# One shared-expert chunk ahead of the expert tiles and seven behind them, summed into the shared buffer, with the last normalisation on ScalarE

## The chip, the cores and the metric

The kernel runs on one core of a Trainium2 chip. The metric is the device time of one execution in microseconds. The profile comes from one more execution, whose own time stands beside its span below. TensorE (PE) multiplies and transposes, VectorE (DVE) and ScalarE (ACT) compute element by element, GpSimd (POOL) masks, adds and issues the indirect DMAs, SyncE (SP) issues the direct DMAs.

## What is computed

Four layers on 4096 tokens of 128 numbers, each with a layer norm ahead, one behind, and a residual addition. The first three are an attention with 16 heads over 1024 tokens a sequence, a block with a small attention and eight experts, and a causal attention. The fourth is the layer that the change is about:

```python
topk_idx, topk_w = _gate(x, gate_w, gate_bias)          # 4 of 16 experts a token
combine_w = (jax.nn.one_hot(topk_idx, E, dtype=x.dtype) * topk_w[..., None]).sum(1)
g = jnp.einsum('th,eih->tei', x, gate_proj)
u = jnp.einsum('th,eih->tei', x, up_proj)
act = jax.nn.silu(g) * u
y = jnp.einsum('tei,ehi,te->th', act, down_proj, combine_w)
sg = x @ shared_gate_w.T                                # shared expert, 352 wide
su = x @ shared_up_w.T
y = y + jax.nn.silu(sg) * su @ shared_down_w.T
...
x = x + _layernorm(moe(_layernorm(x)))                  # the outer line, shortened
```

## The kernel before

The tokens lie in 32 token tiles of 128, 8 chunks of 512 (four tiles) and 4 batches of 1024 (two chunks). At build time `order()` writes one list, `ORDER`, of steps; every engine walks that list and does its own part of each step, with semaphores between engines. The attention's score blocks ("ticks") form the backbone, and other work is filled in from a background queue: a step is due some units after the steps it names, and `spread_of` says how many units it keeps VectorE and POOL taken for the planner.

The fourth layer runs so. Routing on VectorE (steps G, I, J, H, K) picks four experts a token and computes the row that each of a token's four copies gets in a buffer in DRAM, `expert_rows`, sorted by expert; the last step of I casts these row numbers (`IDX`, L1413). Step U (L774, POOL) scatters the normalised rows there by an indirect DMA, 32 for a batch. The rows are then worked off in 158 expert tiles of 128 rows of one expert, 79 for each of two shares (batches 0 and 1; batches 2 and 3): T0 loads 128 rows (SP, L692; the first load of a share waits for all of its scatters), T1 transposes (PE L1083), T2 multiplies by gate and up (L1089), ACT takes Silu (L911), DVE multiplies (L1657), T3 transposes (L1096, copied at L1663), T4 multiplies by the down weights (L1106, copied at L917) and SP stores the rows back (L696). Six row buffers let loads run ahead. SP loads the experts' down weights (L681, 1408 KB) when the first "up" step comes.

The shared expert runs in "up" and "down" steps, three to a chunk: two products for gate and up (L1046, L1047), Silu (L899), gate×up on DVE (L1674), and down (L1066). A chunk's sum goes to SBUF (Y0, ACT L923), is transposed (Y1, PE L944) and copied by DVE into `YSH` (L1684), which lies in the memory called VG. `SHARED` says which chunks come ahead of the expert tiles and which behind.

When a share's tiles are stored, POOL gathers them (step A, L785): 16 indirect DMAs for a chunk, into one of two buffers (in PR and WT). Step Y2 then weighs and sums on DVE. Its part 0 is one piece: sixteen operations (L1697) that form YN = weight × gathered row + YN, the first of four from YSH. Its parts 0 to 3 also hold the statistics of the norm (L1247 to L1267), part 4 normalises (L1273, L1274), part 5 adds to X (L1705) and SP stores the chunk (L700).

While the last attention still runs, POOL also masks the diagonal blocks (L765), which the products (L1024) wait for, and adds finished chunks to X (L805).

The piece that is cut up by the change:

```python
if k == 0 and m == 1:
    ...
    for q in range(CT):
        t = c * CT + q
        v.wait_ge(gathered[c % 2][q], 16 * CHOSEN * (c // 2 + 1))
        for n in range(CHOSEN):
            step_done(v.scalar_tensor_tensor(YN[:, q, :], GA[c % 2][:, q, n, :], WK[:, t, n:n + 1],
                                             YN[:, q, :] if n else YSH[:, t, :], ALU.mult, ALU.add))
```

## Time and profile before

| what | us |
|---|---|
| median of 3 runs (lowest to highest) | 2076.36 (2072.25 to 2076.36) |
| the profiled execution | 2082.88 |
| its span in the trace | 2081.1 |
| PE busy | 1754.2 (84%) |
| ACT busy | 1485.5 (71%) |
| DVE busy | 916.4 (44%) |
| POOL busy | 568.1 (27%) |

The shares are averages over stages with different limits: until about 1620 us the attentions and the first expert layer run, with ScalarE and TensorE both near full; the expert layer is the last 460 us. A time in the trace counts from the start of the span. In the rows of a timeline stand the start, the duration, engine, line, operation, destination, source, shapes, the count of instructions in the row, and in brackets the idle time before it with what ended it. The stage table lists busy time and instructions for PE, PEld (weight loads), DVE, ACT and POOL. "Clock" is the granted clock of TensorE as a share of its upper level, 2.4 GHz; 0.50 is the lower one, 1.2 GHz.

### The profile page before, as it was taken

To read this page: it belongs to the slowest core of one execution; us is meant where nothing else is said; L and a number is where in the kernel's file an instruction comes from. 1 tells how busy PE (TensorE), PEld (TensorE's weight loads), DVE (VectorE), ACT (ScalarE), POOL (GpSimd) and SP (SyncE) were. 2 spreads that over 40 slices of the span, in tenths; PEclk is the share of its full clock that TensorE was granted. 3 is DMA by queue.
4 is the path that set the end of the run, shared out by engine and by line. 5 is a ranking of instruction groups with operands and counts; after the bars stand their busy time and mean duration, and the time that the engine had idled before them with its cause. 6 is when DMAs were issued, how large, how long until landed. Compare 5 with 4: busy or idle time off the path is not lost.

```text
span 2081.1 us, 34546 instructions
## 1 busy us (share of the span) xinstructions
PE 1754.2 (84%) x11590; PEld 646.3 (31%) x11590; DVE 916.4 (44%) x3060; ACT 1485.5 (71%) x1735; POOL 568.1 (27%) x683
## 2 busy tenths in 40 slices
PE   4898988889888888888999997788889789987870
PEld 1222222122212221121343443222323356665630
DVE  4244343223301101010477786456666556456546
ACT  3998999999999999999544445788879234433320
POOL 2231222212100000000013232442752536265065
PEclk9999999999999999999999997999999989998995
DMA  4544454444311010100003122331341223343212
GB/s 108 170 133 137 133 182 133 140 173 133 128 28 31 25 32 24 32 24 16 1 19 108 41 81 72 123 114 47 117 162 47 61 81 114 102 120 102 71 51 58
DMA packets 145236, 180.69 MB, mean 87 GB/s; under 512 B 18971, under 2 KB 118683, under 8 KB 139163
## 3 DMA queue, kind: packets, MB, share of 16 engines
q1 hardware_dynamic: 130771, 116.93, 19.4%
q0 software_dynamic: 14240, 60.84, 8.2%
q8 instruction: 132, 2.16, 0.4%
q14 instruction: 93, 0.76, 0.1%
HBM read 79.27 MB, written 98.44 MB: 85 GB/s over the span
## 4 chain that ended last, share of the span: by engine, by line
PE 44%; ACT 25%; issue 13%; DVE 12%; POOL 4%; DMA 1%; DVEq 0%; SPq 0%; POOLq 0%; ACTq 0%
ACT PR L830 23%; PE PS L1024 11%; PE PS L1089 6%; PE PS L1066 5%; PE PS L1004 5%; PE PS L1038 4%; PE PS L1106 3%; PE PS L944 2%; PE PS L1154 2%; PE PS L1096 2%; POOL PR L785 1%; POOL WT L785 1%; DVE YN L1697 1%; DVE PR L1672 1%; DVE YN L1274 1%
## 5 line engine op out<-in xcount | busy, mean ns | idle before, releaser
L830 ACT ACTIVATE PR<-PS 128x1536 f32<-128x1536 f32 (+1 forms) x972 | 1195.5, 1408 | 82.4 <-PE PS L1004 81.4
L1024 PE MATMUL PS<-PR,VG 128*32 128x512 f32 (+3 forms) x5632 | 717.1, 588 | 31.2 <-POOL PR L765 17.0
L1004 PE MATMUL PS<-QG,KG 32*128 32x512 bf16 (+4 forms) x2816 | 376.3, 377 | 124.6 <-ACT PR L830 104.6
L1004 PEld LDWEIGHTS PS<-QG,KG 32*128 32x128 bf16 (+1 forms) x2816 | 95.2, 92 | 668.4 <-ACT PR L830 548.8
L1321 DVE COPY OSB<-PS 128x512 f32<-128x512 f32 x32 | 22.1, 691 | 440.5 <-PE PS L1024 440.4
L1024 PEld LDWEIGHTS PS<-PR,VG 128*32 128x32 f32 x5632 | 118.2, 109 | 218.1 <-issue 185.0
L721 POOL MEMSET VG<- 128x1024 f32 x37 | 35.1, 950 | 516.8 <-PE PS L1024 516.8
L1066 PE MATMUL PS<-PR,MW 128*128 128x512 f32 x304 | 159.0, 607 | 16.9 <-DVE PR L1672 15.5
L897 ACT ACTIVATE PR<-PS,b 128x512 f32<-128x512 f32 x128 | 87.4, 686 | 114.8 <-PE PS L1038 114.7
L746 POOL TENSOR_TENSOR SQ<-QKF 128x512 bf16<-128x512 f32 (+1 forms) x22 | 29.7, 1351 | 446.8 <-issue 217.2
L1089 PE MATMUL PS<-MW,KG 128*128 x316 | 138.3, 520 | 12.9 <-DVE KG L1657 3.7
L774 POOL DMA_INDIRECT expert_rows<-WT,IDX x128 | 125.4, 979 | 72.0 <-DVE IDX L1413 36.3
L1038 PE MATMUL PS<-MT,MW 128*128 128x512 f32 x256 | 131.7, 597 | 1.1 <-DVE OSB L1321 1.1
L1672 DVE TENSOR_TENSOR PR<-PR,WT 128x512 f32<-128x512 f32 x128 | 97.8, 769 | 69.4 <-ACT PR L897 66.7
L765 POOL TENSOR_SCALAR_AFFINE_SELECT PR<-PR 128x512 f32<-128x512 f32 x128 | 80.2, 647 | 149.9 <-ACT PR L830 149.6
L911 ACT ACTIVATE KG<-PS 128x176 f32<-128x176 f32 x158 | 50.1, 317 | 89.5 <-PE PS L1089 89.5
L917 ACT ACTIVATE KG<-PS 128x128 f32<-128x128 f32 x158 | 43.8, 277 | 90.0 <-PE PS L1106 88.6
L1657 DVE TENSOR_TENSOR KG<-KG,PS 128x176 f32<-128x176 f32 x158 | 53.3, 337 | 119.7 <-ACT KG L911 118.4
L1106 PE MATMUL PS<-PR,KG 88*128 x632 | 102.0, 286 | 0.7 <-ACT KG L917 0.6
L785 POOL DMA_INDIRECT PR<-expert_rows,IDX x64 | 62.5, 977 | 134.7 <-DMA expert_rows<-KG 116.4
L1106 PEld LDWEIGHTS PS<-PR,KG 88*128 88x128 f32 x632 | 87.0, 200 | 4.3 <-issue 4.1
L1066 PEld LDWEIGHTS PS<-PR,MW 128*128 128x128 f32 x304 | 57.2, 193 | 93.3 <-issue 62.8
(213 smaller groups left out, 1856.1 us busy)
## 6 DMA issues: line engine op xcount, KB each, us to landing
expert_rows<-WT POOLq DMA_DIRECT2D x42, 1024.0 KB, 5.6
KG<-k_rows SPq DMA_DIRECT2D x64, 256.0 KB, 3.2
KG<-k_rows SPq DMA_DIRECT2D x32, 512.0 KB, 3.9
KG<-expert_rows SPq DMA_DIRECT2D x158, 64.0 KB
expert_rows<-KG SPq DMA_DIRECT2D x158, 64.0 KB
QG<-q_rows SPq DMA_DIRECT2D x64, 128.0 KB, 3.4
QG<-q_rows SPq DMA_DIRECT2D x32, 256.0 KB, 4.9
q_rows<-PT SPq DMA_DIRECT2D x16, 192.0 KB, 2.8
```

The lines of the kernel that those rows point to most:

```text
L765: last = pool.affine_select(area, area, pattern=[[0, QH], [1, P]], base=0, channel_multiplier=-1, compare_op=ALU.is_ge, fill=0.0)
L774: pool.indirect_dma_start(XS[SHARE_OF[b]][:, :], bass.IndirectOffsetOnAxis(IDX[:, t, k:k + 1], 0), XN3[:, t, :], None)\
L785: pool.indirect_dma_start(GA[c % 2][:, q, k, :], None, XS[p][:, :], bass.IndirectOffsetOnAxis(IDX[:, t, k:k + 1], 0))\
L830: act.activation(PR[:, at:at + n, :], PS[:, bank:bank + n, :], ACT.Exp, scale=LAYERS[a].scale).then_inc(exped, 1)
L897: act.activation(h, PS[:, i % 4, :], ACT.Gelu, bias=w["b1"][:, j:j + 1]).then_inc(act_done[0], 1)
L1004: last = pe.matmul(PS[:, slot(e) + n, col:col + CHUNK - off], KG[k][r0:r0 + rows, h // L.hps, kt * P:(kt + 1) * P], QG[k][r0:r0 + rows, h ...
L1024: last = pe.matmul(PS[32 * h:32 * h + 32, ACC, off:CHUNK], VG[:, v, kt, h, :], PR[:, (TB.at[u] + h) % RINGS[a], col:col + CHUNK - off], st ...
L1038: last = pe.matmul(PS[:, i % 4, :], experts0["w1"][:, col], x_t, start=True, stop=True)
L1066: pe.matmul(PS[:, acc, :], down[:, j, :], HB[:, i % HRING[m], :], start=(j == 0 and m == 1), stop=(j == NT[m] - 1)).then_inc(down_done[m], 1)
L1089: pe.matmul(PS[:, 2 + j % 2, 0:2 * I1], XTT[j % 2], MW[:, bass.ds(expert_of[j] * (2 * I1), 2 * I1)], start=True, stop=True).then_inc(gu_do ...
L1106: last = pe.matmul(PS[:, 6, 0:P], HT[j % 2][:, h * P:(h + 1) * P], DOWN[:, bass.ds(expert_of[j] * (2 * P) + h * P, P)], start=(h == 0), st ...
L1672: v.tensor_tensor(h, h, WT[:, tokens(c)], ALU.mult).then_inc(hidden, 1)
```

## The change

- `SHARED` is cut at chunk 1 instead of 4: three shared iterations run ahead of the expert tiles and 21 behind.
- Weighing becomes a step of its own, Z, for each token tile: four operations that write into `YSH`. For chunks 1 to 6 (`SHARED_LAST`) the gathered rows come first: the first of the four is a multiplication (`tensor_scalar`, without YSH), and the chunk's shared output is added onto YSH later (Y1). For chunks 0 and 7 YSH holds the shared output before.
- Y2 of this layer keeps statistics and the addition, on YSH in place. Its part 4 is a small shift (−mean × rstd) on DVE; ACT normalises, one ACTIVATE for each token tile. Y2 of chunks 1 to 7 comes after the tiles.
- Batch 1's scatters no longer wait for the last tick, and a scatter counts 4 units on POOL instead of 5. Routing steps of batch 2 stand first in the queue; the router's product of chunk 6 comes after the first tile. In the second shared part the background queue is looked at three times an iteration instead of once.

```diff
--- before.py
+++ after.py
...
-SHARED = ((0, 4), (4, CHUNKS))
+SHARED = ((0, 1), (1, CHUNKS))
+SHARED_LAST = range(1, CHUNKS - 1)
...
-           "L": 2, "G": 5, "B": 4, "T": 4, "Y1": 4, "I": 8, "J": 5, "K": 3, "H": 16}
-    pool = {"S": 11 if step[1] < 2 else 22, "VG": 7, "U": 5, "A": 5}
-    if kind == "Y2" and step[1] == 1 and step[3] == 0:
-        return 16, 0
+           "L": 2, "G": 5, "B": 4, "T": 4, "Y1": 4, "I": 8, "J": 5, "K": 3, "H": 16, "Z": 4}
+    pool = {"S": 11 if step[1] < 2 else 22, "VG": 7, "U": 4, "A": 5}
...
-            add(("L", m, c), (src, 8), *([(("G", m, c // 2 - 1, 1 + ROUTE_PARTS[m]), 0)] if c >= 2 else []))
...
-                        add(("U", 1, b, n, k), (("I", 1, b, PARTS["I"] - 1), 6), *([(former, 0)] if n or k else []),
-                            *([(("tick", 1, PHASES[1][1] - 1), 4)] if (b, n, k) == (1, 0, 0) else []))
+                        add(("U", 1, b, n, k), (("I", 1, b, PARTS["I"] - 1), 6), *([(former, 0)] if n or k else []))
...
-            else:
...
-                    for k in range(CHOSEN):
-                        former = ("A", 1, c, q, k - 1) if k else ("A", 1, c, q - 1, CHOSEN - 1) if q else ("A", 1, c - 1, CT - 1, CHOSEN - 1)
-                        add(("A", 1, c, q, k), (("T4", SHARE_AT[SHARE_OF[c // 2] + 1] - 1), 12), *([(former, 0)] if c or q or k else []),
-                            *([(("Y2", 1, c - 2, 0), 0)] if c >= 2 else []))
-                add(("Y2", m, c, 0), (("Y1", m, c), 8), (("A", 1, c, CT - 1, CHOSEN - 1), 30), *([(("Y2", m, c - 1, 5), 0)] if c else []))
...
+                add(("Y1", m, c), (("Y0", m, c), 6), *([(("Z", 1, c, CT - 1), 0)] if c in SHARED_LAST else []))
+    for c in range(CHUNKS):
+        for q in range(CT):
+            for k in range(CHOSEN):
+                former = ("A", 1, c, q, k - 1) if k else ("A", 1, c, q - 1, CHOSEN - 1) if q else ("A", 1, c - 1, CT - 1, CHOSEN - 1)
+                add(("A", 1, c, q, k), (("T4", SHARE_AT[SHARE_OF[c // 2] + 1] - 1), 12), *([(former, 0)] if c or q or k else []),
+                    *([(("Z", 1, c - 2, CT - 1), 0)] if c >= 2 else []))
+            add(("Z", 1, c, q), (("A", 1, c, q, CHOSEN - 1), 14), *([] if c in SHARED_LAST else [(("Y1", 1, c), 2)]),
+                *([(("Z", 1, c, q - 1) if q else ("Z", 1, c - 1, CT - 1), 0)] if c or q else []))
+    for c in range(CHUNKS):
+        add(("Y2", 1, c, 0), (("Y1", 1, c), 4), (("Z", 1, c, CT - 1), 2), *([(("Y2", 1, c - 1, 5), 0)] if c else []))
+        parts("Y2", 1, c, 6)
+    queue.sort(key=lambda entry: entry[0][0] not in ("G", "I", "J") or entry[0][1:3] != (1, SHARES[1][0]))
...
-                background()
-                now += 7 if m == 0 else 11
+                for length in (7,) if m == 0 else (11,) if n == 0 else (3, 4, 4):
+                    background()
+                    now += length
...
+                if kind == "Y2" and step[1] == 1 and step[3] == 4:
+                    c = step[2]
+                    act.wait_ge(y_shifted, c + 1)
+                    for t in range(c * CT, (c + 1) * CT):
+                        last = act.activation(YSH[:, t, :], YSH[:, t, :], ACT.Identity,
+                                              bias=MEAN[1][:, t:t + 1], scale=RSTD[1][:, t:t + 1])
+                    last.then_inc(y_normal, 1)
...
-                        ins = v.tensor_copy(YSH[:, tiles(c), :], PS[:, BG, :].rearrange("p (t m) -> p t m", t=CT))
+                        src = PS[:, BG, :].rearrange("p (t m) -> p t m", t=CT)
+                        if c in SHARED_LAST:
+                            ins = v.tensor_tensor(YSH[:, tiles(c), :], YSH[:, tiles(c), :], src, ALU.add)
+                        else:
+                            ins = v.tensor_copy(YSH[:, tiles(c), :], src)
...
-                    if k == 0 and m == 1:
-                        if c:
-                            v.wait_ge(finished[1], c)
-                        for q in range(CT):
-                            t = c * CT + q
-                            v.wait_ge(gathered[c % 2][q], 16 * CHOSEN * (c // 2 + 1))
-                            for n in range(CHOSEN):
-                                step_done(v.scalar_tensor_tensor(YN[:, q, :], GA[c % 2][:, q, n, :], WK[:, t, n:n + 1],
-                                                                 YN[:, q, :] if n else YSH[:, t, :], ALU.mult, ALU.add))
-                        v.nop().then_inc(combined, 1)
+                    y = YN[:, :, :] if m == 0 else YSH[:, tiles(c), :]
                     if k < 4:
-                        go_on(step[0:3], statistics(1, c, lambda q: YN[:, q, :]), k == 3)
-                    if k == 4:
-                        step_done(normalise(1, c, YN[:, :, :], YN[:, :, :]))
+                        go_on(step[0:3], statistics(1, c, lambda q: y[:, q, :]), k == 3)
+                    if k == 4 and m == 1:
+                        mean, rstd = MEAN[1][:, tiles(c)], RSTD[1][:, tiles(c)]
+                        v.scalar_tensor_tensor(mean, mean, -1.0, rstd, ALU.mult, ALU.mult).then_inc(y_shifted, 1)
+                    if k == 4 and m == 0:
+                        step_done(normalise(1, c, y, y))
                     if k == 5:
-                        v.tensor_tensor(X[:, tiles(c), :], X[:, tiles(c), :], YN[:, :, :], ALU.add).then_inc(finished[m], 1)
+                        if m == 1:
+                            v.wait_ge(y_normal, c + 1)
+                        v.tensor_tensor(X[:, tiles(c), :], X[:, tiles(c), :], y, ALU.add).then_inc(finished[m], 1)
...
+                if kind == "Z":
+                    _, _, c, q = step
+                    t = c * CT + q
+                    if q == 0 and c not in SHARED_LAST:
+                        v.wait_ge(emptied, BANK["Y1", 1, c])
+                    v.wait_ge(gathered[c % 2][q], 16 * CHOSEN * (c // 2 + 1))
+                    for n in range(CHOSEN):
+                        if n == 0 and c in SHARED_LAST:
+                            last = v.tensor_scalar(YSH[:, t, :], GA[c % 2][:, q, n, :], WK[:, t, n:n + 1], None, ALU.mult)
+                        else:
+                            last = v.scalar_tensor_tensor(YSH[:, t, :], GA[c % 2][:, q, n, :], WK[:, t, n:n + 1], YSH[:, t, :],
+                                                          ALU.mult, ALU.add)
+                        step_done(last)
+                    if q == CT - 1:
+                        v.nop().then_inc(combined, 1)
```

Line numbers move by 5 to 12: L765 is L770 in the changed kernel, L774 is L779, L805 is L810, L923 is L935, L944 is L956, L1046 is L1058, L1047 is L1059, L1066 is L1078, L1083 is L1095, L1247 is L1259, L1705 is L1717; the weighing is L1728 and L1730, the shift L1711, ACT's normalisation L927.

POOL, at the end of the last attention, before:

```order
L765 AFFINE_SELECT PR<-PR 128x4x128 x16
L805 TENSOR_TENSOR X<-X,Y 128x512
L765 AFFINE_SELECT PR<-PR 128x4x128 x5
L805 TENSOR_TENSOR X<-X,Y 128x512
L765 AFFINE_SELECT PR<-PR 128x4x128 x11
L774 DMA expert_rows<-WT,IDX 43008x128 x16
L805 TENSOR_TENSOR X<-X,Y 128x512
L774 DMA expert_rows<-WT,IDX 43008x128 x80
```

and now:

```order
L770 AFFINE_SELECT PR<-PR 128x4x128 x16
L810 TENSOR_TENSOR X<-X,Y 128x512
L770 AFFINE_SELECT PR<-PR 128x4x128 x5
L779 DMA expert_rows<-WT,IDX 43008x128 x9
L810 TENSOR_TENSOR X<-X,Y 128x512
L770 AFFINE_SELECT PR<-PR 128x4x128
L779 DMA expert_rows<-WT,IDX 43008x128
L770 AFFINE_SELECT PR<-PR 128x4x128 x2
L779 DMA expert_rows<-WT,IDX 43008x128 x9
L770 AFFINE_SELECT PR<-PR 128x4x128
L779 DMA expert_rows<-WT,IDX 43008x128
L770 AFFINE_SELECT PR<-PR 128x4x128 x2
```

The masks (AFFINE_SELECT, with its count) all stood ahead of batch 1's scatters; now the first nine of these stand ahead of the second addition shown, and the other 23 among the last 11 masks, of which the first six are shown.

PE, from the attention's last product to the shared expert (MT holds the transposed input, MW weights, PR the hidden rows and score blocks, KG an expert tile's rows), before:

```order
L1024 MATMUL PS<-PR,VG 32x128 x4
L1046 MATMUL PS<-MT,MW 128x512
L1047 MATMUL PS<-MT,MW 128x512
L1046 MATMUL PS<-MT,MW 128x512
L1047 MATMUL PS<-MT,MW 128x512
L944 MATMUL PS<-ident,OSB 128x128 x4
L1046 MATMUL PS<-MT,MW 128x512
L1047 MATMUL PS<-MT,MW 128x512
L1066 MATMUL PS<-PR,MW 128x512
L1187 MATMUL PS<-ident,AO 128x128 x4
```

and now:

```order
L1036 MATMUL PS<-PR,VG 32x128 x4
L1058 MATMUL PS<-MT,MW 128x512
L1059 MATMUL PS<-MT,MW 128x512
L1058 MATMUL PS<-MT,MW 128x512
L1059 MATMUL PS<-MT,MW 128x512
L1058 MATMUL PS<-MT,MW 128x512
L1059 MATMUL PS<-MT,MW 128x512
L1078 MATMUL PS<-PR,MW 128x512 x3
L1095 MATMUL PS<-ident,KG 128x128 x2
L1097 TENSOR_LOAD TAB
```

The third down product (L1078 x3) is now followed by the first transposes of an expert tile (L1095), 7 rows behind the first shared product; before, they came 42 rows behind it, after all twelve shared iterations.

DVE at the end of the program, before (the last chunk's weighing, then its statistics):

```order
L1705 TENSOR_TENSOR X<-X,YN 128x512
L1697 SCALAR_TENSOR_TENSOR YN<-WT,WK,VG 128x128
L1697 SCALAR_TENSOR_TENSOR YN<-WT,WK,YN 128x128 x3
L1697 SCALAR_TENSOR_TENSOR YN<-WT,WK,VG 128x128
L1697 SCALAR_TENSOR_TENSOR YN<-WT,WK,YN 128x128 x3
L1697 SCALAR_TENSOR_TENSOR YN<-WT,WK,VG 128x128
L1697 SCALAR_TENSOR_TENSOR YN<-WT,WK,YN 128x128 x3
L1697 SCALAR_TENSOR_TENSOR YN<-WT,WK,VG 128x128
L1697 SCALAR_TENSOR_TENSOR YN<-WT,WK,YN 128x128 x3
L1247 BN_STATS ST<-YN 128x6 x4
L1253 TENSOR_TENSOR TMP<-ST 128x4
L1254 TENSOR_TENSOR TMP<-ST 128x4
```

and now:

```order
L1711 SCALAR_TENSOR_TENSOR MEAN<-MEAN,RSTD 128x4
L1730 SCALAR_TENSOR_TENSOR VG<-WT,WK,VG 128x128 x4
L1717 TENSOR_TENSOR X<-X,VG 128x512
L1259 BN_STATS ST<-VG 128x6 x4
L1265 TENSOR_TENSOR TMP<-ST 128x4
...
L1279 SCALAR_TENSOR_TENSOR RSTD<-TMP 128x4
L1711 SCALAR_TENSOR_TENSOR MEAN<-MEAN,RSTD 128x4
L1717 TENSOR_TENSOR X<-X,VG 128x512
L1259 BN_STATS ST<-VG 128x6 x4
...
L1279 SCALAR_TENSOR_TENSOR RSTD<-TMP 128x4
L1711 SCALAR_TENSOR_TENSOR MEAN<-MEAN,RSTD 128x4
L1717 TENSOR_TENSOR X<-X,VG 128x512
```

Behind the last four weighings (L1730) stand the addition of chunk 5, then statistics, shift and addition of chunk 6, then of chunk 7; before, those of chunk 7 alone stood behind the last sixteen.

## Rows read from the trace of the kernel before

**Rows 1.** Stage table: stretch, us, busy us (count) by engine, clock, DMA share, GB/s.

```profile
1621.90:1677.60 55.70, 39.98 (x108) 19.12 (x109) 27.99 (x106) 10.71 (x17) 31.02 (x32) 0.85 0.22 63
...
1984.70:2067.80 83.10, 32.95 (x88) 15.13 (x86) 49.43 (x154) 9.23 (x16) 61.59 (x63) 0.72 0.22 60
```

**Rows 2.** TensorE timeline from shared products to first tile: start us, us, operation.

```profile
1621.94 1.74 PE L1046 MATMUL PS<-MT,MW 128*128 128x512 f32 x2 [1.15 <-DVE OSB L1321]
...
1630.03 1.02 PE L1066 MATMUL PS<-PR,MW 128*128 128x512 f32 x2
...
1667.13 1.09 PE L944 MATMUL PS<-ident,OT 128*128 128x128 f32 x4 [11.63 <-DVE LG L1594]
1669.68 3.78 PE L1066 MATMUL PS<-PR,MW 128*128 128x512 f32 x4 [1.47 <-ACT OT L923]
...
1677.61 0.41 PE L1083 MATMUL PS<-ident,KG 128*128 128x128 f32 x2 [1.52 <-ACT OT L923]
```

**Rows 3.** POOL timeline, attention's end and batch 1's scatters.

```profile
1591.13 1.26 POOL L805 TENSOR_TENSOR X<-X,Y 128x512 f32<-128x512 f32 x1 [11.18 <-DVE Y L1274]
...
1618.36 1.22 POOL L765 TENSOR_SCALAR_AFFINE_SELECT PR<-PR 128x512 f32<-128x512 f32 x2 [1.20 <-ACT PR L830]
1619.74 0.99 POOL L774 DMA_INDIRECT expert_rows<-WT,IDX  x1 [0.16 <-issue]
...
1638.88 0.97 POOL L774 DMA_INDIRECT expert_rows<-WT,IDX  x1 [0.30 <-issue]
...
1670.90 0.96 POOL L774 DMA_INDIRECT expert_rows<-WT,IDX  x1 [0.30 <-issue]
```

**Rows 4.** Timeline of SP's DMA queue, same stretch.

```profile
1620.85 0.39 SPq L681 DMA_DIRECT2D PR<-in_de  x1
1674.21 3.73 SPq L692 DMA_DIRECT2D KG<-expert_rows  x4
```

**Rows 5.** First transposes of tiles, L1083, by stretch: us, PE busy (count).

```profile
1677.60:1756.30 78.70, 11.65 (x43) 6.36 (x43) 0.98 0.34 102
...
1845.20:1946.90 101.70, 12.52 (x43) 6.59 (x42) 0.87 0.35 97
...
1766.40:1845.20 78.80, 13.23 (x49) 6.97 (x49) 1.00 0.37 108
```

**Rows 6.** TensorE timeline among the tiles of the second share.

```profile
1856.45 0.66 PE L1096 MATMUL PS<-ident,KG 128*88 128x128 f32 x2 [5.36 <-DVE KG L1657]
```

**Rows 7.** Gathers of the tail: first, last (POOL timeline), one group.

```profile
1987.02 0.95 POOL L785 DMA_INDIRECT PR<-expert_rows,IDX  x1 [78.73 <-DMA expert_rows<-KG]
...
2067.82 0.96 POOL L785 DMA_INDIRECT WT<-expert_rows,IDX  x1 [0.30 <-issue]
...
L785 POOL DMA_INDIRECT WT<-expert_rows,IDX x31 | 30.6, 988 | 9.5 <-issue 9.5
```

**Rows 8.** VectorE timeline after the last gather's landing.

```profile
2070.44 0.35 DVE L1697 SCALAR_TENSOR_TENSOR YN<-WT,WK,VG 128x128 f32<-128x128 f32 x1 [3.75 <-DMA WT<-expert_rows,IDX]
...
2072.09 0.87 DVE L1247 BATCH_NORM_STATS2 ST<-YN 128x6 f32<-128x128 f32 x4
...
2076.27 0.69 DVE L1273 TENSOR_TENSOR YN<-YN,MEAN 128x512 f32<-128x512 f32 x1
...
2077.72 0.69 DVE L1705 TENSOR_TENSOR X<-X,YN 128x512 f32<-128x512 f32 x1
```

**Rows 9.** TensorE timeline of the tail's shared products.

```profile
1990.16 1.02 PE L1046 MATMUL PS<-MT,MW 128*128 128x512 f32 x2
...
1992.74 1.02 PE L1046 MATMUL PS<-MT,MW 128*128 128x512 f32 x2
```

**Rows 10.** VectorE line L1413: count, ns, first and last start.

```profile
L1413 DVE CAST IDX<-IDXF x4: 181/242/498, 1463.2 to 1748.3; 128x32 int32<-128x32 f32 x4
```

**Rows 11.** VectorE timeline, a gate×up product in the tail.

```profile
2014.19 0.69 DVE L1674 TENSOR_TENSOR PR<-PR,PS 128x512 f32<-128x512 f32 x1 [1.89 <-ACT PR L899]
```

**Rows 12.** ScalarE line L857, scaling and shifting a token tile.

```profile
L857 ACT ACTIVATE XN<-X,SHIFT,RSTD x32: 477/481/499, 1071.9 to 1323.1; 128x128 f32<-128x128 f32 x32
```

More of the change, by code:

```diff
@@ L217, in order, with parts @@
     before = {k: CHAINS[n - 1] for n, k in enumerate(CHAINS) if n}
-    def parts(kind, a, c):
+    def parts(kind, a, c, last=0):
         for k in range(1, PARTS[kind]):
-            add((kind, a, c, k), ((kind, a, c, k - 1), 0))
+            add((kind, a, c, k), ((kind, a, c, k - 1), last if k + 1 == PARTS[kind] else 0))
     def chain(a, c):
@@ L274, in order @@
             src = ("W", 1, c) if m == 0 else ("P1", 3, c)
-            add(("L", m, c), (src, 8), *([(("G", m, c // 2 - 1, 1 + ROUTE_PARTS[m]), 0)] if c >= 2 else []))
+            add(("L", m, c), (src, 8), *([(("T4", 0), 0)] if (m, c) == (1, CHUNKS - 2) else []), *([(("G", m, c // 2 - 1, 1 + ROUTE_PARTS[m]), 0)] if c >= 2 else []))
             if c % 2:
```

7 lines of the change are left out of this document (3 added, 4 removed).

## The prediction

> **What bounds the kernel now.** Two views: the table of engine times by stage, which cuts the second half of the span at the events this change touches, then the timelines inside each stage. In the stretch from the first shared product to the first expert tile, 1621.9 to 1677.6 [rows 1], TensorE works 40 of 55.7 us at a lowered clock, and the tiles start only when four chunks of the shared expert are through: first product at 1621.94, first down product at 1630.03, an 11.6 us hole, the last products at half clock, first transpose of a tile at 1677.61 [rows 2]. Nothing else could start the tiles earlier there, because on POOL the scatters of batch 1 stand behind the last mask of the attention: first at 1619.74, last at 1670.90 [rows 3], and the row loads follow at 1674.21 [rows 4]. The tiles then have a pace that depends on VectorE. In 78.8 us 48 tiles pass, 1.64 us each, when VectorE has little else (a tile whose record crosses an edge is counted on both sides, so 49 stand there); the first 42 tiles take 78.7 and 42 later ones 101.7 [rows 5], where 1.64 each would be 68.9. In the slow stretch VectorE combines four chunks, each in one block, and TensorE waits 5.36 us for a tile's gate×up product behind such a block [rows 6]. The end is a chain: 64 gathers on POOL from 1987.02 to 2067.82 [rows 7], then the last token tile's weighing, statistics, normalisation and add on VectorE [rows 8], then the store.
>
> **The change, part by part.** Sums stand against the profiled execution, 2082.88 us; its span is 2081.1, and the median of the runs is 2076.36, 6.5 lower.
>
> *A, the start of the tiles.* Before, 55.7 us lie between the first shared product and the first tile. With one chunk ahead, three gate/up pairs come before the downs, ending where the third pair ended, 1630.03; three downs at 0.86 (the step from 1990.16 to 1992.74 is three products, 2.58 [rows 9]) give 1632.6, an output copy of about 0.6 follows, and the tile's transpose comes at 1633.3: 11.4 instead of 55.7, so −44.3. The row loads could be the next limit, but the scatters are moved too. That move costs: 32 scatters now stand among the last masks. One takes (1638.88 − 1619.74)/15 = 1.276 [rows 3], 32 take 40.8. They can start when the index of batch 1 is cast, 1579.98 [rows 10]. The first nine fill 11.5 us up to 1591.5, where POOL sat idle until its addition at 1591.13 [rows 3]; the addition (1.26), the other 23 scatters and the 11 masks that stand among them (0.61 each, two in 1.22 [rows 3]) take 1.3 + 29.3 + 6.7 and end at 1628.8. Before, the last mask ended at 1619.58. So 9.2 of the 48.8 us is exposed, if nothing idles on POOL in between. Nine or ten scatters in a row, 11.5 to 12.8 us, then hold one mask, and attention's score buffers cover a part of each. Batch 0's scatters also stand denser (planned at four units instead of five); six more by the place of the last value copies would be 7.7 us at most; I take 2. Bounds: 0 (no mask is on the path) and 48.5 (none hidden); I take 11, near the count above. The first tile's rows are not late: the last scatter of batch 1 ends before 1628.8, and 2.4 us passed between scatter end and load before [rows 3, 4]. A = −44.3 + 11 = **−33**.
>
> *B, the tiles.* Of the combining, chunks 0 to 3 keep sixteen weighing operations each, now in four pieces of 1.65 (2070.44 to 2072.09 [rows 8]), 6.6 a chunk; only chunk 0 keeps its statistics beside the tiles (4.18 from 2072.09 to 2076.27 [rows 8], plus shift and add, 0.9 or so). VectorE's extra work falls from 4 × 13.0 (6.6 + 4.18 + 1.45 + 0.73 [rows 8]) = 51.8 to 26.4 + 5.1 = 31.5, and no piece reaches the 5 us that made the hole. If the excess over 68.9, 32.8, goes as that work, it falls to 19.9: −13. Bounds: none gained (order, not length, made the wait), and −23 (only an excess of 0.23 us per tile, that of the first stretch, stays: 9.8 for 42 tiles [rows 5]). Against that, the normalising and routing of the last batch, which VectorE did in the 28.0 busy us of the stretch that vanishes [rows 1] (less 12 gate×up products at 0.69 [rows 11], some 20), partly moves beside the first tiles; a part of the routing is now planned earlier. At the first stretch's rate, where that kind of work stood and 9.8 were lost, I take +2, between 0 and +7. B = **−11**.
>
> *C, the tail.* Before, from the last landing to the last addition's end: 2070.44 to 2078.41, 8.0 [rows 8]. Now the last weighing is followed by chunk 5's addition (0.7), all of chunk 6 and all of chunk 7: each 4.2 of statistics, a 0.2 shift, four ScalarE normalisations at 0.48 [rows 12] with a handover, and 0.7. That is 1.65 + 0.7 + 2 × 7.1 = 16.5, less some overlap of handover: +8. Ahead of it VectorE has, in the tail: 21 gate×up products and 7 sums or copies at 0.69, 16 weighings of 1.65 and seven chunks of 5.1, together 81 us (19 + 26 + 36) beside gathers that take 81 [rows 7]. So VectorE is nearly full, but the gathers still pace. TensorE's 21 iterations at 2.58 [rows 9] are 54 and lie under it. Bounds: +3 if chunk 6 fits into waits for gathers, +14 if chunk 5's statistics slip behind as well.
>
> Edits without a term: the dropped scatter dependency and the sorted routing queue are priced in A and B. The DOWN weights' load, 1408 KB, is issued about with the first product [rows 4] and was needed over 56 us later; now some 14 us, the first tile's. At the old stretch's mean rate, 63 GB/s [rows 1], it would take 23, 9 too long, but that mean holds the empty holes too: I take nothing and keep +9 for the range.
>
> Sum −33 − 11 + 8 = −36: 2046.9 on the profiled run, **2040** on the median.
>
> **Rivals.**
> *R1, the masks starve attention (slower).* If nothing covers POOL's scatters, 48.5 us are exposed. Three runs of nine or ten then also leave TensorE idle over 5 us, after which it works at half clock: after the 11.6 us hole four down instructions take 3.78, where two take 0.86 elsewhere [rows 2, 9]. A hole of 5.4 cost 8.2 in all (32.8/4), 2.8 beyond its length: 8.4 for three. −44.3 + 56.9 − 11 + 8 = +10: 2086. It decides from 47 us exposed on. Against it: POOL sits idle 11.18 us before its addition there [rows 3].
> *R2, the tail's products fall to half clock.* At double the 2.58 (four instructions in 3.78 [rows 2], two in 0.86 [rows 9]) the 21 iterations take 108, not 54, 27 more than the gathers' 81. Chunk 7's gathers wait for chunk 5's weighing, which VectorE reaches in its order behind those products: −36 + 27 = −9, so 2067. For it: granted clock 0.72 in the tail [rows 1], and VectorE full.
> *R3, the second share waits for its scatters.* Its first row load comes some 73 tiles after the first tile (79 tiles to a share, six row buffers), 120 us at 1.64. Batch 3's 32 scatters take 41 of them, so its index must be cast by 79 us, the 48th tile. Its routing now runs beside the tiles, behind that of batch 2, and may take until about then; SP, in order, would also hold finished tiles' stores. Ten microseconds late are +10: 2050. Against it: part of the routing is put ahead.
> *R4, weighing holds the gathers.* The 24 weighings that become a single-source multiply are new beside POOL's gathers; no row here has that pair, and beside the two-source weighing of before a gather took 0.99 [rows 7]. If each holds a gather for its own length, 0.35 [rows 8], that is +4 in the tail and +4 among the tiles: 2048. The Trainium skill (SBUF — State Buffer, Who interferes with whom) says that a single-source VectorE operation in its two-port mode takes a port pair from GpSimd, which then cannot write descriptors, and the later of the two waits in full; it speaks against this part of the change, and no run here shows it yet.
>
> **How the numbers follow.** The forecast has 0.70, R2 0.10, R3 0.10, R4 0.05, R1 and what else undoes the move 0.05. The low end takes A with half of the exposed scatters (−39), B at −23 and C at +3: −59, 2018. The high end takes in R2, 2067; A with 22 exposed, B at nothing, the DOWN load at +9 and C at +14 would come to +1, but seldom together. R1 is left out above. 0.2%, 4 us, is about what a measurement of this kernel tells from no change: faster 0.92, same 0.03, slower 0.05.
>
> **What would show it.** A: the first tile's transpose 10 to 13 us after the first shared product, the last mask about 9 us later relative to the index cast, and holes before masks shrinking. B: no 5 us hole on TensorE between tiles in the second share, 42 tiles in 85 to 92 us. C: gathers still 1.26 to 1.28 apart without holes, and 15 to 17 us from the last landing to the last addition. Wrong, if attention's last part grows by over 25, if the gathers show holes on the weighing (R2), or if the load of the second share's first tile waits on scatters (R3).

## The result and the profile after

The changed kernel takes 2046.55 us (median of 4 runs, 2044.65 to 2050.13) against 2076.36 before: a ratio of 0.9861, 95% interval 0.9841 to 0.9882. That is 29.8 us less. The forecast was 36 less, 2040, in a range from 2018 to 2067. The profiled execution took 2047.49, its span in the trace 2045.8. The busy times from its page:

```profile
PE 1750.2 (86%) x11590; PEld 642.6 (31%) x11590; DVE 905.6 (44%) x3052; ACT 1498.5 (73%) x1767; POOL 568.2 (28%) x683
```

| stretch of the trace | before | after | change | forecast |
|---|---|---|---|---|
| up to the index cast of batch 0 | 1463.2 | 1457.1 | −6.1 | none |
| to the index cast of batch 1 | 116.3 | 123.6 | +7.3 | +2 |
| to the first shared product | 42.5 | 52.3 | +9.8 | +9 |
| to the first tile's transpose | 55.7 | 11.9 | −43.8 | −44 |
| tile 0 to tile 138 | 269.3 | 259.5 | −9.8 | −11 |
| to the last gather's issue | 120.9 | 120.6 | −0.3 | 0 |
| to the last addition's end | 10.6 | 18.1 | +7.5 | +8 |

In the last column stand the prediction's terms by stretch. The first row is no effect of the change: up to there both kernels hold the same instructions in the same order on every engine, and in the twelve profiles of this study the cast of batch 0 stands anywhere from 1452.7 to 1463.2. The profile of before was the latest of them. So the comparison of the two profiled executions, −35.4, holds 6.1 us of that; the other rows sum to −29.3, and the medians differ by 29.8.

The casts of the row numbers, VectorE's line for `IDX` in the end of the attention (count, ns, first and last start), before:

```profile
L1413 DVE CAST IDX<-IDXF x2: 303/400/498, 1463.2 to 1579.5; 128x32 int32<-128x32 f32 x2
```

and after:

```profile
L1425 DVE CAST IDX<-IDXF x2: 303/401/499, 1457.1 to 1580.7; 128x32 int32<-128x32 f32 x2
```

The last start less the first is 116.3 and 123.6. (The prediction's 1579.98 is the end of the cast that starts at 1579.5; [rows 10], over all four casts, does not show it.) The first shared product and the first tile on the TensorE timeline after (start, duration, idle before):

```profile
1632.97 2.04 PE L1058 MATMUL PS<-MT,MW 128*128 128x512 f32 x2 [1.10 <-DVE OSB L1333]
...
1644.86 0.41 PE L1095 MATMUL PS<-ident,KG 128*128 128x128 f32 x2 [0.73 <-ACT OT L935]
```

Against [rows 2], 1621.94 to 1677.61, the first tile follows the first product at 1644.86 − 1632.97 = 11.89 us, and no hole of over 1.1 us stands between. POOL's timeline over the attention's end shows what the first of these two times costs:

```profile
1581.47 0.98 POOL L779 DMA_INDIRECT expert_rows<-WT,IDX  x1 [0.31 <-DVE IDX L1425]
...
1591.68 1.08 POOL L779 DMA_INDIRECT expert_rows<-WT,IDX  x1 [0.30 <-issue]
1592.79 1.27 POOL L810 TENSOR_TENSOR X<-X,Y 128x512 f32<-128x512 f32 x1
...
1628.56 1.23 POOL L770 TENSOR_SCALAR_AFFINE_SELECT PR<-PR 128x512 f32<-128x512 f32 x2
```

The nine scatters now start with the cast, the addition that came at 1591.13 in [rows 3] ends them at 1592.79 with no idle time before it, masks come one or two at a time behind runs of scatters, and the last two masks end at 1629.8, 48.6 us after the cast at 1581.2; in [rows 3] they ended at 1619.58, 39.6 after the cast.

The tiles, by the same view as [rows 5], before (tiles 0 to 84, 84 to 138, both):

```profile
1677.60:1825.50 147.90, 23.16 (x84) 12.35 (x85) 0.99 0.35 103
1825.50:1946.90 121.40, 15.87 (x55) 8.36 (x55) 0.89 0.36 101
1677.60:1946.90 269.30, 39.02 (x139) 20.70 (x139) 0.94 0.36 102
```

and after:

```profile
1644.80:1800.80 156.00, 23.18 (x84) 12.44 (x85) 0.98 0.32 95
1800.80:1904.30 103.50, 15.00 (x55) 7.86 (x55) 0.98 0.42 115
1644.80:1904.30 259.50, 38.19 (x139) 20.30 (x139) 0.98 0.36 103
```

The holes of 5.36 us, of which [rows 6] shows one of four, are gone; the longest idle time that TensorE has for the gate×up product in the second share is in this trace

```profile
1879.26 0.42 PE L1108 MATMUL PS<-ident,KG 128*88 128x128 f32 x2 [1.51 <-DVE KG L1669]
```

and the granted clock of that stretch is 0.98 instead of 0.89. The last 42 of these tiles, for which [rows 5] has 101.70 us and the prediction set 85 to 92, take less:

```profile
1824.90:1904.30 79.40, 11.57 (x43) 6.07 (x43) 1.00 0.42 114
```

The gathers of the tail, first and last:

```profile
1944.22 0.95 POOL L790 DMA_INDIRECT PR<-expert_rows,IDX  x1 [59.30 <-DMA expert_rows<-KG]
...
2024.87 0.95 POOL L790 DMA_INDIRECT WT<-expert_rows,IDX  x1 [0.30 <-issue]
```

64 in 81.6 us, against 81.8 in [rows 7]. VectorE's end, from the last landing on, which answers to [rows 8]:

```profile
2027.37 1.52 DVE L1730 SCALAR_TENSOR_TENSOR VG<-WT,WK,VG 128x128 f32<-128x128 f32 x4 [0.42 <-DMA WT<-expert_rows,IDX]
2029.03 0.69 DVE L1717 TENSOR_TENSOR X<-X,VG 128x512 f32<-128x512 f32 x1
...
2035.68 0.69 DVE L1717 TENSOR_TENSOR X<-X,VG 128x512 f32<-128x512 f32 x1 [1.72 <-ACT VG L927]
...
2042.32 0.69 DVE L1717 TENSOR_TENSOR X<-X,VG 128x512 f32<-128x512 f32 x1 [1.72 <-ACT VG L927]
```

The last weighing is followed by chunk 5's addition, then twice by statistics, a wait of 1.72 us for ScalarE and an addition: 2027.37 to 2043.01, 15.6 us, where it was 8.0.

### The profile page after: what moved, and what is told of

It is laid out like the page before. It is cut to its first block, busy times and chain, and to the rows that moved or that the text cites. A ratio compares the mean times of both kernels' runs of the same rounds, so it can differ in the third digit from the quotient of the medians.

```text
span 2045.8 us, 34557 instructions
## 1 busy us (share of the span) xinstructions
PE 1750.2 (86%) x11590; PEld 642.6 (31%) x11590; DVE 905.6 (44%) x3052; ACT 1498.5 (73%) x1767; POOL 568.2 (28%) x683
## 4 chain that ended last, share of the span: by engine, by line
PE 38%; ACT 25%; issue 15%; DVE 11%; POOL 9%; DMA 2%; SPq 0%; DVEq 0%; POOLq 0%; ACTq 0%
ACT PR L835 23%; PE PS L1036 10%; PE PS L1050 5%; PE PS L1016 5%; PE PS L1078 5%; PE PS L1101 4%; POOL expert_rows L779 3%; POOL PR L790 3%; PE PS L1118 2%; POOL WT L790 2%; PE PS L956 2%; PE PS L1166 2%; PE PS L1108 1%; POOL PR L770 1%; DVE PR L1684 1%
## 5 line engine op out<-in xcount | busy, mean ns | idle before, releaser
L1078 PE MATMUL PS<-PR,MW 128*128 128x512 f32 x304 | 157.2, 601 | 18.6 <-DVE PR L1684 15.5
L779 POOL DMA_INDIRECT expert_rows<-WT,IDX x128 | 126.2, 986 | 106.6 <-DVE IDX L1425 71.4
L1101 PE MATMUL PS<-MW,KG 128*128 x316 | 135.9, 512 | 18.1 <-ACT KG L910 6.6
L770 POOL TENSOR_SCALAR_AFFINE_SELECT PR<-PR 128x512 f32<-128x512 f32 x128 | 80.1, 646 | 138.1 <-ACT PR L835 137.8
L922 ACT ACTIVATE KG<-PS 128x128 f32<-128x128 f32 x158 | 43.8, 277 | 70.9 <-PE PS L1118 69.9
L1078 PEld LDWEIGHTS PS<-PR,MW 128*128 128x128 f32 x304 | 56.7, 191 | 95.5 <-issue 61.6
```

The costliest lines, as they stand in the source:

```text
L770: last = pool.affine_select(area, area, pattern=[[0, QH], [1, P]], base=0, channel_multiplier=-1, compare_op=ALU.is_ge, fill=0.0)
L779: pool.indirect_dma_start(XS[SHARE_OF[b]][:, :], bass.IndirectOffsetOnAxis(IDX[:, t, k:k + 1], 0), XN3[:, t, :], None)\
L1078: pe.matmul(PS[:, acc, :], down[:, j, :], HB[:, i % HRING[m], :], start=(j == 0 and m == 1), stop=(j == NT[m] - 1)).then_inc(down_done[m], 1)
L1101: pe.matmul(PS[:, 2 + j % 2, 0:2 * I1], XTT[j % 2], MW[:, bass.ds(expert_of[j] * (2 * I1), 2 * I1)], start=True, stop=True).then_inc(gu_do ...
```

## The experiments

The theory after reading both traces: the time came from the tiles' earlier start (A) and the shorter pieces among the tiles (B), and parts were given back in three places: 7.3 us for batch 0's scatters, 9.8 for batch 1's, 7.5 in the tail. Each rival is named with its run. All ratios are against the kernel before.

**Batch 0's scatters apart again.** 

```diff
-    pool = {... "U": 4, "A": 5}
+    pool = {... "U": 5 if len(step) > 2 and step[2] == 0 else 4, "A": 5}
```

> Edit: the scatters of batch 0 count 5 units on POOL for the planner again, those of batches 1 to 3 stay at 4. In the changed kernel 123.6 us lie between the index casts of batch 0 and batch 1, before 116.3: 7.3 more, where the prediction had 2. Theory (the denser scatters of batch 0 among the masks cost this, and buy nothing, since batch 1's scatters start with their own index cast): 116 to 117.5 us between the casts, the 52.3 us from the second cast to the first shared product stay, the tiles start 6 to 7.3 us earlier, total 2039 to 2041. Rival (the stretch is longer because routing steps of batch 2 were put first on VectorE): 123 to 124 us again, total 2046.

Measured: 2036.77, ratio 0.9804 (0.9789 to 0.9820). Its casts:

```profile
L1425 DVE CAST IDX<-IDXF x2: 277/388/499, 1456.0 to 1572.6; 128x32 int32<-128x32 f32 x2
```

116.6 us, as before the change; the 52.6 from the second cast to the first product stayed. Batch 2's routing still stood first, so the rival is out. The denser scatters cost 7 us and bought nothing: batch 1's scatters wait for their own cast. The median fell by 9.8, nearly 3 us more than these 7, and stands 2 us below what was expected; single executions of either kernel lie 4 to 5.5 us apart, and what made these 3 us is not shown.

**Batch 1's scatters behind the last mask again.**

```diff
-                        add(("U", 1, b, n, k), ..., *([(former, 0)] if n or k else []))
+                        add(("U", 1, b, n, k), ..., *([(former, 0)] if n or k else []),
+                            *([(("tick", 1, PHASES[1][1] - 1), 4)] if (b, n, k) == (1, 0, 0) else []))
```

> Edit: the scatters of batch 1 wait for the attention's last tick again; all else as changed. Theory (32 scatters and 11 masks in one row on POOL set the end of the attention): from the cast of batch 1's index to the first shared product 42.5 us as before instead of 52.3; but the scatters then take 40.8 us behind the last mask and the first tile's transpose comes some 33 us behind the shared product instead of 11.9 in the changed kernel (40.8 + 2.4 to the load + 3.4 to the transpose, from 2.4 us ahead of the product: 43 less what the plan overlaps; so 42 to 45 after it). Net +20 to +23, total 2066 to 2070. Rival (the masks were not on the path, the 9.8 us come from VectorE or the queues): 52 us again, and the total rises by 31 or more, 2078 and over.

Measured: 2064.29, ratio 0.9942 (0.9922 to 0.9962). Its casts, TensorE's first shared product and first tile, and POOL's last masks and last scatter:

```profile
L1426 DVE CAST IDX<-IDXF x2: 279/388/498, 1455.8 to 1580.0; 128x32 int32<-128x32 f32 x2
```

```profile
1623.98 1.10 PE L1059 MATMUL PS<-MT,MW 128*128 128x512 f32 x2 [1.10 <-DVE OSB L1334]
...
1668.54 0.45 PE L1096 MATMUL PS<-ident,KG 128*128 128x128 f32 x1 [23.36 <-DMA KG<-expert_rows]
```

```profile
1620.44 1.22 POOL L771 TENSOR_SCALAR_AFFINE_SELECT PR<-PR 128x512 f32<-128x512 f32 x2 [1.20 <-ACT PR L836]
...
1663.22 0.97 POOL L780 DMA_INDIRECT expert_rows<-WT,IDX  x1 [0.30 <-issue]
```

First product 44.0 us after the cast instead of 52.3: the masks among scatters were on the path. The last mask ends at 1621.7, the scatters at 1664.2, and the first tile waits 23.36 us for its rows, 44.6 after the product. The total is 2 us under what was expected. Letting these scatters in among the masks costs the product 8 us and brings the tiles 33 us nearer to it. Of that difference of 24 the medians show 18, since the 138 tiles, once begun, take 253.9 us here instead of 259.5.

**One piece for a chunk's weighing.**

```diff
-            add(("Z", 1, c, q), (("A", 1, c, q, CHOSEN - 1), 14), ...
+            add(("Z", 1, c, q), (("A", 1, c, CT - 1, CHOSEN - 1), 14), ...
+    if kind == "Z":
+        return (0 if step[3] else 16), 0
```

> Edit: the four weighing steps of a chunk are again one piece of sixteen operations, due when the chunk's last gather is; the work is the same. The tiles 84 to 138 took 121.4 us before and 103.4 in the changed kernel. Theory 1 (the length of a piece makes the holes): four holes of about 5 us on TensorE come back, each followed by a stretch at half clock, 54 tiles take 115 to 122 us, total 2058 to 2066. Theory 2 (VectorE's total work beside the tiles decides, as the prediction's proportion had it): 101 to 106 us, total within 3 us of 2046.5.

Measured: 2063.72 (2053.99 to 2069.38), ratio 0.9943 (0.9925 to 0.9962). The median lies in the range of theory 1, but the traced execution, 2053.99, is the fastest of the five: what made the others 6.5 to 15 us longer stands in no trace, and what follows holds for that one execution. All holes of over 4 us on TensorE among its tiles, and the windows of the tiles:

```profile
1815.98 0.65 PE L1110 MATMUL PS<-ident,KG 128*88 128x128 f32 x2 [4.36 <-DVE KG L1671]
...
1839.61 0.42 PE L1110 MATMUL PS<-ident,KG 128*88 128x128 f32 x2 [4.24 <-DVE KG L1671]
...
1863.63 0.54 PE L1110 MATMUL PS<-ident,KG 128*88 128x128 f32 x2 [4.31 <-DVE KG L1671]
...
1887.53 0.54 PE L1110 MATMUL PS<-ident,KG 128*88 128x128 f32 x2 [4.15 <-DVE KG L1671]
```

```profile
1637.00:1789.00 152.00, 23.34 (x84) 12.61 (x85) 0.99 0.33 98
1789.00:1902.80 113.80, 15.39 (x54) 8.11 (x55) 0.94 0.38 104
1637.00:1902.80 265.80, 38.74 (x138) 20.71 (x139) 0.97 0.35 101
```

Four holes of 4.2 to 4.4 us are back, as in no other variant of the changed kernel. The two transposes behind the first hole take 0.65 us instead of 0.42, behind the others 0.42 to 0.54, so the half clock that was expected behind each did not come back in full. Tiles 84 to 138 take 113.8, all 138 take 265.8, 6.3 more than in the changed kernel and 3.5 less than before. So the length of the pieces is a cause, but not all of it: the expected 115 to 122 for the 54 tiles was not reached, and the other 3.5 us may be the balance of the work that left the tiles (statistics, normalisation and addition of three chunks) and the work that came; that is not shown. The rest of this execution's loss, 8.9 us, stands in the tail, where the last chunk's sixteen operations stand behind chunk 6's statistics:

```profile
2030.72 6.17 DVE L1732 SCALAR_TENSOR_TENSOR VG<-WT,WK,VG 128x128 f32<-128x128 f32 x16
```

**The routing order as before.**

```diff
-    queue.sort(key=lambda entry: entry[0][0] not in ("G", "I", "J") or ...)
-            add(("L", m, c), (src, 8), *([(("T4", 0), 0)] if (m, c) == (1, CHUNKS - 2) else []), ...
+            add(("L", m, c), (src, 8), ...
```

> Edit: batch 2's routing steps no longer stand first in the queue, and the router's product of chunk 6 no longer waits for the first tile. The first 84 tiles took 147.9 us before and 156.0 in the changed kernel. Theory (the loss is routing and normalising of batches 2 and 3 that now falls beside tiles because these start 43 us earlier; the two edits only set its order): the 84 tiles still take 153 to 160 us; batch 3's index cast moves to after the 51st tile, and the second share's first load waits longer than 1.7 us for its scatters, so total 2046 to 2058. Rival (the two edits themselves push the work beside the tiles): 84 tiles in 148 to 151 us, total 2039 to 2043.

Measured: 2043.29 (2037.46 to 2046.17), ratio 0.9835 (0.9812 to 0.9859). The first 84 tiles took 151.7 us, between the two. Batch 3's index came 94.1 us after the first tile, earlier than the 98.7 of the changed kernel, and the second share's load waited 0.8 us; that part of the expectation was wrong. The total is at the upper end of the rival's. All tiles up to 138 took 255.1 us instead of 259.5. Whether that is the edit's was asked again below.

**The changed kernel once more.**

> The changed kernel once more, without an edit, to see how far its stages differ from one profile to the next. Theory (what the plan sets is the same in each execution): 123 to 125 us between the casts of batches 0 and 1, 51.5 to 53 us from the second cast to the first shared product, 11 to 12 us to the first tile, 15.65 from the last landing to the end; the first 84 tiles, which took 156.0, 155.6, 152.3 and 152.0 us in four kernels with the same plan there, between 151 and 157. Median 2044 to 2049. Rival (the spread of the first 84 tiles comes from the edits): 156 again.

Measured: 2046.41, ratio 0.9862 (0.9847 to 0.9877). 123.9 us between the casts, 52.7 to the product, 11.9 to the tile, 15.6 at the end: these hold from one execution to the next. The first 84 tiles do not:

```profile
1643.90:1796.40 152.50, 23.07 (x85) 12.41 (x85) 1.00 0.33 97
1796.40:1903.10 106.70, 15.09 (x55) 7.91 (x54) 0.97 0.40 111
1643.90:1903.10 259.20, 38.16 (x139) 20.33 (x139) 0.99 0.36 103
```

152.5 and 106.7 instead of 156.0 and 103.5, with 259.2 instead of 259.5 for both. Only the sum can be read, 10 us under before. How it divides into work added to the first 84 tiles (+4.6 to +8.1) and holes taken from the next 54 (−14.7 to −17.9) is known to 3.5 us, and before has one trace only. Part of the difference is to be seen: here the second share has a longer hole than the 1.51 us above, and behind it on VectorE stands a wait.

```profile
1809.13 0.66 PE L1108 MATMUL PS<-ident,KG 128*88 128x128 f32 x2 [3.43 <-DVE KG L1669]
```

```profile
1807.19 1.51 DVE L1730 SCALAR_TENSOR_TENSOR VG<-PR,WK,VG 128x128 f32<-128x128 f32 x4 [3.67 <-DMA PR<-expert_rows,IDX]
```

VectorE had come to the second share's first weighing before its gathered rows had landed and waited 3.67 us for them, and the tile's product stands behind that weighing in its list. Two other variants show the same, with holes of 3.48 (VectorE normalises again) and 3.62 (scatters of both batches at five units). In the ten traces with short pieces every idle time of over 1 us that TensorE has for this product in the second share, the 1.51 above too, stands behind a weighing that waited 1.3 to 3.9 us for its rows. Without that wait a piece of 1.5 us left no idle time of over 1 us.

**VectorE normalises again.** The edit takes out the shift and ScalarE's four operations and puts `step_done(normalise(1, c, y, y))` back at part 4.

> Edit: VectorE normalises the last layer's chunks itself again (two operations, 1.45 us a chunk) instead of a 0.16 us shift and four ScalarE operations that VectorE waits 1.72 us for. Theory (in the tail the gathers pace, and VectorE has just enough room): the 1.3 us that each of six chunks adds to VectorE fill its waits, the last weighing still starts 2.5 us after the last gather's issue, and from there to the last addition it is 0.9 us shorter than the changed kernel's 15.65, 14.8: total 2045 to 2047. Rival (VectorE is so full behind the last products that its work decides): the last weighing starts 4 us or more late, chunks slip behind it, 18 us or more from the last landing to the end, total 2049 to 2054.

Measured: 2044.17 (2042.90 to 2044.76), ratio 0.9847 (0.9825 to 0.9869). The last weighing and the last addition:

```profile
2024.45 1.51 DVE L1718 SCALAR_TENSOR_TENSOR VG<-WT,WK,VG 128x128 f32<-128x128 f32 x4
...
2038.56 0.69 DVE L1705 TENSOR_TENSOR X<-X,VG 128x512 f32<-128x512 f32 x1
```

14.8 us as expected (2024.45 to 2039.25), with the last weighing 3.25 instead of 2.5 us behind the last issue; the total is 1 us below what was expected. The normalisation on ScalarE is not shown to gain anything here: the two operations of 0.69 are shorter than a shift and a wait of 1.72 where nothing else can be done meanwhile.

**Two chunks ahead.**

```diff
-SHARED = ((0, 1), (1, CHUNKS))
-SHARED_LAST = range(1, CHUNKS - 1)
+SHARED = ((0, 2), (2, CHUNKS))
+SHARED_LAST = range(2, CHUNKS - 1)
```

> Edit: two shared chunks ahead of the tiles and six behind. The tiles start three iterations later (2.58 us each, 7.7; 19.6 instead of 11.9 us behind the first shared product). Theory (the 15.65 us behind the last landing stand there because VectorE, with some 81 us of work, finished no sooner; taking three gate×up products, a sum and a chunk's statistics, 7.9 us, out of the tail lets chunk 6's statistics come before the last weighing): 9 to 11.5 us from the last landing to the end, the tiles lose 1 to 3 us to chunk 1's statistics, total 2048 to 2053. Rival (the order of the steps, not VectorE's load, puts chunks 6 and 7 behind the last weighing): 15.7 us again, total 2054 to 2057.

Measured: 2048.56 (2042.68 to 2052.11), ratio 0.9859 (0.9834 to 0.9884). The total is in the expected place, by errors that cancel. From the last weighing to the end it takes 8.4 us: with less work planned ahead of it, chunk 6's statistics stand before the last weighing. The edit changes the planned load and, with it, the order of the list, so it does not show which of the two kept chunks 6 and 7 behind. And the first tile comes 30.6 us behind the product, not 19.6:

```profile
1632.45 2.04 PE L1058 MATMUL PS<-MT,MW 128*128 128x512 f32 x2 [1.10 <-DVE OSB L1333]
...
1656.13 0.98 PE L956 MATMUL PS<-ident,OT 128*128 128x128 f32 x4 [0.88 <-DVE Y L1588]
1663.00 0.66 PE L1095 MATMUL PS<-ident,KG 128*128 128x128 f32 x2 [5.89 <-issue]
```

VectorE's timeline says why:

```profile
1656.02 0.87 DVE L1259 BATCH_NORM_STATS2 ST<-Y 128x6 f32<-128x128 f32 x4
...
1661.53 0.68 DVE L1700 COPY VG<-PS 128x512 f32<-128x512 f32 x1
```

The copy that empties the shared chunk's transposes (L1700) stands behind the statistics and normalisation of the attention's last chunk, and behind it ScalarE's copy of the next chunk, for which the first tile waits. That work then no longer falls beside tiles, and the first 84 take 150.7, the least of all changed kernels.

**Scatters of both batches at five units, routing order as before.**

```diff
+    pool = {... "U": (5, 5, 4, 4)[step[2]] if kind == "U" else 4, "A": 5}
```

> Edit: scatters of batches 0 and 1 count 5 units on POOL (batch 1 so has 26 of its 32 ahead of the last mask, 6 behind it, instead of 32 and 0), those of batches 2 and 3 stay at 4; batch 2's routing is not put first and the router's product of chunk 6 doesn't wait for the first tile. Theory (scatters among the masks cost the attention what POOL needs for them beyond its idle time): from the cast of batch 1's index, 26 scatters, an addition and 11 masks take 33.2 + 1.3 + 6.7 = 41.2 us instead of 48.9, so the first shared product comes 44 to 46 us after the cast instead of 52.3; the last scatter ends some 50 us after it, and its rows are loaded before the first transpose, still 11.9 us behind the product. With 4.3 us in the first 84 tiles and 7 us between the casts against the changed kernel: total 2025 to 2031. Rival (the row loads, behind the last scatters, now decide): first transpose 16 us or more behind the product, total 2032 to 2036.

Measured: 2034.77 (2033.38 to 2040.95), ratio 0.9808 (0.9786 to 0.9830). Its casts, first product and first tile:

```profile
L1424 DVE CAST IDX<-IDXF x2: 497/518/539, 1457.4 to 1573.3; 128x32 int32<-128x32 f32 x2
```

```profile
1619.90 1.10 PE L1057 MATMUL PS<-MT,MW 128*128 128x512 f32 x2 [1.10 <-DVE OSB L1332]
...
1634.63 0.45 PE L1094 MATMUL PS<-ident,KG 128*128 128x128 f32 x1 [3.82 <-DMA KG<-expert_rows]
```

46.6 us from the cast to the product, 6 less than with all 32 scatters ahead of the last mask: the count of 26 holds within 1 us of its 44 to 46. But the first tile now waits 3.82 us for its rows, so half of it is given back. Both the theory and its rival are in part right, and the total, above the expected 2025 to 2031, is not clear of that of the first experiment.

**The end of chunks 6 and 7 together.** On top of that kernel. Chunk 6 keeps its own batch-norm statistics; the small steps are done once on 128x8, and VectorE normalises chunk 6 while ScalarE does chunk 7.

```diff
+                    if m == 1 and c == CHUNKS - 2:
+                        if k == 0:
+                            ...
+                                last = v.bn_stats(ST[1][:, c * CT + q, :], y[:, q, :])
+                        continue
+                    pair = 2 if m == 1 and c == CHUNKS - 1 else 1
...
-                        go_on(step[0:3], statistics(1, c, lambda q: y[:, q, :]), k == 3)
+                        go_on(step[0:3], statistics(1, c, lambda q: y[:, q, :], pair), k == 3)
```

> Edit on top of the kernel with spread scatters: chunk 6's batch-norm statistics stay in their place, but the sixteen small steps after them are done once for chunks 6 and 7 together, and VectorE normalises chunk 6 while ScalarE does chunk 7. Theory (behind the last landing the end is VectorE's chain of short steps, twice): weighing 1.6, addition 0.7, statistics 0.9, one chain 3.3, shift 0.2, normalising and adding 2.1 on VectorE beside 1.9 on ScalarE, addition 0.7: 9.5 to 10.5 us instead of 15.65, and 5 to 6 us less than the kernel it stands on. Rival (VectorE's backlog, not this chain, sets the end): less than 2 us gained.

Measured: 2031.03 (2025.07 to 2034.09), ratio 0.9780 (0.9756 to 0.9804). VectorE's end:

```profile
2015.79 1.52 DVE L1744 SCALAR_TENSOR_TENSOR VG<-WT,WK,VG 128x128 f32<-128x128 f32 x4 [0.53 <-DMA WT<-expert_rows,IDX]
...
2023.28 0.17 DVE L1718 SCALAR_TENSOR_TENSOR MEAN<-MEAN,RSTD 128x8 f32<-128x8 f32 x1
2023.48 0.69 DVE L1726 TENSOR_TENSOR VG<-VG,RSTD 128x512 f32<-128x512 f32 x1
...
2025.55 0.68 DVE L1731 TENSOR_TENSOR X<-X,VG 128x512 f32<-128x512 f32 x1
```

10.4 us instead of 15.7, as expected; the median fell by 3.7, less than the expected 5 to 6, and single executions of the two kernels overlap. The chain of short steps takes 3.4 us for eight columns where it took 3.3 for four, so doing it once saves some 3 of the 5.2 us. The other 2 come from the waits for ScalarE: two of 1.72 before, and now two operations of 0.69 on chunk 6 in their place.

**The routing order on top of that.**

> Edit on top of the kernel with spread scatters and paired end: batch 2's routing stands first in the queue again and the router's product of chunk 6 waits for the first tile, as in the change. Theory (these two edits only set the order of work that falls beside the tiles, and the 4.3 us that the kernel without them showed in its first 84 tiles lie within that stretch's own spread): 84 tiles in 151 to 157 us, total 2028 to 2034. Rival (they cost the tiles 4 us): 84 tiles 3 us or more above those of the kernel without them (153.3), total 2034 to 2038.

Measured: 2031.85 (2029.29 to 2036.30), ratio 0.9794 (0.9780 to 0.9807). The first 84 tiles took 156.9 us, at the upper end of what the theory gave and 3.6 above the kernel without the edit, as the rival had it; but the changed kernel's own two traces differ as much (156.0 and 152.5). All 138 took 259.0 against 258.0, and the total, 0.8 us apart, is the theory's. The two routing edits are worth at most some 3 us and not shown to be worth anything.

## Why the prediction was right, and where it was off

**A** (−33 forecast, −26.7 measured). The start of the tiles is right to half a microsecond (−44.3 and −43.8), and so is the count of POOL's work behind the second cast (9.2 and 9.8), of which the gate's return gave 8.3 back. The term that failed is the sentence "Batch 0's scatters also stand denser … I take 2": it cost 7.3, almost the stated upper end of 7.7, shown by the run that undid it alone. POOL had no room where they stand: from 1474.5 to 1500.5 no idle time between its instructions is over 0.31 us, so next to nothing of the at most 7.7 us of additional scatters was hidden. That is 5.3 of the 6.6 us by which the median missed the forecast; the rest is spread over the other terms, none of which missed its sum by more than 1.2.

**B** (−11 forecast, −9.8 measured). The sum is right by luck: two sizes were off in opposite ways. Work that fell beside the first tiles cost 4.6 to 8.1 where 2 was taken (bound 7), and the stretch with the weighing gained 14.7 to 17.9 where 13 was taken. Over the last 42 tiles, on which the 13 was worked out, the gain is 21 to 22.4, almost the bound of 23, and the sign of 85 to 92 us was missed (79.4, and 80.8 in the second trace); the tiles before them lost 11 to 12.5, in part because weighing now starts eight or nine tiles earlier. The proportion used, excess as VectorE's work, was too timid: in the traced execution of the block experiment a piece's length alone carries 6 us of it, through holes that come back with 4.2 to 4.4 us each.

**C** (+8 forecast, +7.5 measured). The steps stand as they were counted, 15.6 against 16.5. The reason given, that VectorE is nearly full, did not hold: of the 80.8 us from 1944.2 to 2025.0 it was busy 57.7, and 15.2 it waited for ScalarE's Silu. What stands behind the last weighing is what the list puts there; planning 7.9 us less work ahead of it shortened the end to 8.4.

**The rivals.** R1: the masks were starved by 17 us in all, not by 47 or more. R2: the tail's products did not lose the clock; a row of them takes 1.02 us, as in [rows 9], from 1941.35 to 1994.64, TensorE's granted clock from 1944.2 to 2025.0 was 0.86, above the 0.72 of [rows 1], and the gathers have no hole. R3 came close. Batch 3's index was cast 98.7 us after the first tile, past the 79 us that the prediction set, and the load of the second share did wait for scatters:

```profile
SPq L693 <- DMA expert_rows<-WT,IDX: 1.7, 1, 1.7
```

1.7 us, which the six row buffers covered. R4: see the last section. The DOWN load's possible 9 us did not appear: the first tile's last product started at 1651.97 without a wait for it.

## What to carry to other kernels

When work is moved in among an engine's due work, count the engine's whole row from the moment that the moved work may start to the last due instruction, and hold it against the time it had; this came out within 1 us twice (9.2 counted and 9.8 measured, 44 to 46 and 46.6), while a guess for "a little denser" missed by 5. Cut a block that runs beside a pipeline into pieces (6.2 us blocks left four holes of 4.2 to 4.4, pieces of 1.5 none of over 1 unless they waited), and put no piece where its data has not landed yet (holes of up to 3.6). Where they end the program, spend the short fixed steps once for several chunks. And set two profiled executions against each other from the first moved instruction on, since what lies ahead differed here by 6 us with no cause in the change.
